# Cross-attention with the values stationary and the probabilities streamed

## What was changed

`vo` keeps only the values. In the new `values(v)`, `vo` of one head (77 context tokens by 64) is stationary and 256 tokens of `pT` stream; the two heads of a pair go to PSUM partitions 0 to 63 and 64 to 127, so the result is already transposed and ScalarE copies it, not yet divided, into `o2T`. The denominators come from products of `pT` with constant columns (`den_cols`, 32 wide, four partition groups of one bank). One reciprocal of 256 columns per sequence follows, further products with `rec_rows` spread it to all 128 partitions (`spread`), and VectorE multiplies `o2T` in place (`divide`). For the first three sequences of a group the projection moves to the head of the sequence, `first_queries` moves between the two spreading steps, and the order of VectorE and ScalarE follows. The diff, cut to its core:

```diff
@@ -52,10 +52,12 @@
 
 
 
-A_ORDER = (["S0", "S1", "S2", "S3", "S4", "S5", "XN3", "O0", "S6", "S7", "O1", "O2", "O3"]
+A_ORDER = (["S0", "S1", "S2", "S3", "O0", "S4", "S5", "XN3", "O1", "S6", "S7", "O2", "O3"]
            + ["XN2'", "Q0'", "Q1'", "Q2'", "Q3'", "NM'"])
-D_ORDER = ([f"PV{v}" for v in range(8)] + ["PROJ'", "X2a", "LOG"] + [f"MAX{m}'" for m in range(8)]
+D_EARLY = (["PROJ'", "DEN", "LOG", "REC0", "REC1", "REC2", "REC3", "X2a"] + [f"MAX{m}'" for m in range(8)]
            + ["RANK"])
+D_LATE = (["DEN", "LOG", "REC0", "REC1", "PROJ'", "REC2", "REC3", "X2a"] + [f"MAX{m}'" for m in range(8)]
+          + ["RANK"])
 A_END, D_END = ["XN3."], ["LOG.", "RANK."]
 PAIRS = B // 2
 A_FIRST = (["CTX.0"] + [f"{name}.{i + (name == 'CTX')}" for i in range(PAIRS)
...
@@ -455,16 +464,25 @@
                 s.done(nc.gpsimd.iota(id_all[32 * q:32 * (q + 1), :, :], pattern=[[N, B], [-SHIFT, 2]], base=q + SHIFT,
                                       channel_multiplier=WS))
             s.done(nc.gpsimd.memset(no_id[:], B * N))
-            nc.gpsimd.memset(vo[:], 1.0).then_inc(constants, 1)
+            s.done(nc.gpsimd.memset(den_cols[:], 0.0))
+            for w in range(4):
+                s.done(nc.gpsimd.memset(den_cols[:, w, 8 * w:8 * w + 8], 1.0))
+            s.done(nc.gpsimd.memset(rec_rows[:], 0.0))
+            for g in range(4):
+                s.done(nc.gpsimd.affine_select(out=rec_rows[:, :, g % 2 * D2:(g % 2 + 1) * D2],
+                                               in_=rec_rows[:, :, g % 2 * D2:(g % 2 + 1) * D2],
+                                               compare_op=ALU.not_equal, fill=1.0, base=-32 * g,
+                                               pattern=[[-8, 4], [0, D2]], channel_multiplier=1))
+            nc.gpsimd.memset(vo[:], 0.0).then_inc(constants, 1)
             pool.wait_ge(constants, 3)
 
             def product_of(n, i, query, probabilities):
                 make_product(pool, nc.gpsimd.tensor_tensor, n, i, query, probabilities,
                              lambda ins: then(pool, ins, product, product_count(n, i)))
 
-            def add_projection_bias(j, b, loads):
-                pool.wait_ge(tile_in[b % 2], loads)
-                then(pool, nc.gpsimd.tensor_tensor(xb[:, b % 2], xb[:, b % 2],
+            def add_projection_bias(j):
+                pool.wait_ge(tile_in[j % 2], 32 * (j // 2 + 1))
+                then(pool, nc.gpsimd.tensor_tensor(xb[:, j % 2], xb[:, j % 2],
                                                    bproj_b[:].unsqueeze(1).to_broadcast([P, 2, C]), ALU.add),
                      xb_biased, j + 1)
 
...
@@ -954,16 +979,18 @@
             tt, reduce = nc.vector.tensor_tensor, nc.vector.tensor_reduce
             over_experts = [P, 2, E]
 
-            def head_outputs(u, j, b, last):
-
-                ps, value = full(f"PV{u}", j, b, last)
-                ps = ps.rearrange("p (h c) -> p h c", h=4)
-                if u >= 4 and u % 2 == 0:
-
-                    dve.wait_ge(a_full, A(f"O{u // 2 - 2}", j, b, last)[0] + 1)
-                s.done(nc.vector.reciprocal(rden[:], ps[:, :, D2]))
-                then(dve, tt(o2[:, u // 2 % 2, u % 2, :].rearrange("p (h d) -> p h d", h=4),
-                             ps[:, :, 0:D2], rden[:].unsqueeze(2).to_broadcast([P, 4, D2]), ALU.mult), d_done, value)
+            def reciprocals(j, b, last):
+
+                ps, value = full("DEN", j, b, last)
+                then(dve, nc.vector.reciprocal(rec[:], ps[:, 0:2 * P]), d_done, value)
+
+            def divide(r, j, b, last):
+
+                dve.wait_ge(a_done, A(f"O{r // 2 * 2 + 1}", j, b, last)[0] + A_BANKS + 1)
+                ps, value = full(f"REC{r}", j, b, last)
+                u = r // 2 * 4 + r % 2
+                mine = o2T[:, u:u + 3:2, :]
+                then(dve, tt(mine, ps.rearrange("p (u n) -> p u n", u=2), mine, ALU.mult), d_done, value)
 
             def residual2(half, g, j, b, last):
 
...
@@ -1023,6 +1050,8 @@
                     j = g * GB + b
                     first = g == 0 and b == 0
                     last = not more and b == GB - 1
+                    if b < GB - 1:
+                        start_sequence(j, b)
                     if more and b == 0 and g == 0:
                         norm1_stats(n)
                         norm1(n)
...
@@ -1033,7 +1062,6 @@
                     if more and b == 2:
                         window_total(n)
                     for u in range(CH):
-                        head_outputs(u, j, b, last)
                         if more and b == 0 and u >= 1:
                             for part in QKV_PARTS[u]:
                                 window_qkv(n, *part)
...
@@ -1045,27 +1073,34 @@
                             sum_values(n, 0)
                         if more and b == 3 and u in (1, 3, 5):
                             sum_values(n, 5 + u // 2)
-                    if not last:
-                        start_sequence(j, b)
                     if more and b == 0:
                         sum_scores(n, 0)
                     if more and b == 1:
                         sum_scores(n, 7)
                     if more and b == 2:
                         sum_values(n, 1)
-                    residual2(0, g, j, b, last)
+                    reciprocals(j, b, last)
                     if first:
 
                         ps, value = full("LOG", j, b)
                         then(dve, nc.vector.memset(idle[:], 0.0), d_done, value)
                     else:
                         logits("LOG", j, b, last)
+                    if b < GB - 1:
+                        split_queries(j, b)
+                    divide(0, j, b, last)
+                    divide(1, j, b, last)
+                    if more and b == GB - 1:
+                        start_sequence(j, b)
+                    divide(2, j, b, last)
+                    divide(3, j, b, last)
+                    residual2(0, g, j, b, last)
                     if not more and b < 2:
                         nc.vector.memset(xs[:, 2 * b], 0.0)
                         nc.vector.memset(xs[:, 2 * b + 1], 0.0)
                     if more and b == 1:
                         window_scale(n)
-                    if not last:
+                    if more and b == GB - 1:
                         split_queries(j, b)
                     if more and b == 0:
                         sum_scores(n, 1)
...
@@ -1319,8 +1354,8 @@
 
                 ps = freeD("X2a", j, b, last)
                 for u in range(CH):
-                    if u % 2 == 0:
-                        take_a(f"O{u // 2}", j, b, last)
+                    if u % 4 < 2:
+                        pe.wait_ge(d_done, Dd(f"REC{u // 4 * 2 + u % 2}", j, b, last)[0] + D_BANKS + 1)
                     ins = mm(ps[:, 0:C], o2T[:, u, 0:P], wo[:, u, :], start=u == 0, stop=u == CH - 1)
                 ins.then_inc(d_full, 1)
 
...
@@ -1381,28 +1416,45 @@
                             score_products(w, i)
                             score_shifts(w, i)
 
+                    def denominators(w):
+
+                        ps = freeD("DEN", j, b, last)
+                        for g in range(4):
+                            ins = mm(ps[32 * g:32 * (g + 1), 0:N], den_cols[:, w, :],
+                                     pT[:, (2 * w + g % 2) % 4, g // 2 * N:(g // 2 + 1) * N], start=w == 0, stop=w == 3)
+                        if w == 3:
+                            ins.then_inc(d_full, 1)
+
                     def values(v):
 
-                        w, t = v // 2, v % 2
+                        w, i = v // 2, v % 2
                         if v == 0:
                             pe.wait_ge(v_in, (j + 1) * 16)
-                        take_a(f"S{2 * w + 1}", j, b, last)
-                        ps = freeD(f"PV{v}", j, b, last)
-                        for m in range(4):
-                            ins = mm(ps[:, m * P:(m + 1) * P],
-                                     pT[:, (2 * w + m % 2) % 4, (m // 2) * N + t * P:(m // 2) * N + (t + 1) * P],
-                                     vo[:, 4 * w + m, :], start=True, stop=True)
-                        ins.then_inc(d_full, 1)
-
-                    def turn_output2(m):
-                        pe.wait_ge(d_done, Dd(f"PV{2 * m + 1}", j, b, last)[0] + D_BANKS + 1)
-                        ps = freeA(f"O{m}", j, b, last)
-                        for u in range(2):
-                            for t in range(2):
-                                ins = nc.tensor.transpose(ps[:, (2 * u + t) * P:(2 * u + t + 1) * P],
-                                                          o2[:, m % 2, t, u * P:(u + 1) * P], ident[:])
-                        ins.then_inc(a_full, 1)
-
+                        if i == 0:
+                            take_a(f"S{2 * w + 1}", j, b, last)
+                            denominators(w)
+                        ps = freeA(f"O{w}", j, b, last)
+                        for m in range(2):
```

(99 more changed lines are left out.)

## What the kernel has to compute

```python
def _L0_xattn_ref(x, context, Wq, Wk, Wv, Wo, bo):
    ...
    sim = jnp.einsum('bhid,bhjd->bhij', q, k) * SCALE
    attn = jax.nn.softmax(sim, axis=-1)
    out = jnp.einsum('bhij,bhjd->bhid', attn, v)
    out = out.transpose(0, 2, 1, 3).reshape(B, Nq, INNER_DIM)
    return out @ Wo + bo
...
x = x + _L0_xattn_ref(_layernorm(x, axis=-1), ctx_768, L0_xattn_Wq, L0_xattn_Wk, L0_xattn_Wv, L0_xattn_Wo, L0_xattn_bo)
```

## The kernel as it stood

| what | before |
|---|---|
| time, median of 3 | 1220.26 us (1219.96 to 1222.94) |
| the profiled execution's own time | 1214.85 us |
| its span | 1213.1 us |
| TensorE products busy | 1087.2 us (90%) |
| VectorE busy | 837.9 us (69%) |
| ScalarE busy | 585.7 us (48%) |
| GpSimd busy | 628.3 us (52%) |

### Its profile

The page is one execution under the profiler, slowest core; times in us unless marked ns, Lnnn a source line. Parts: engine busy times, 40 slices in busy tenths (PEclk is TensorE's granted clock), DMA queues, the critical chain, the costliest instruction groups (busy, mean ns, idle before and its releaser), DMA issues. The chain is left out here.

```text
span 1213.1 us, 21281 instructions
## 1 busy us (share of the span) xinstructions
PE 1087.2 (90%) x7718; PEld 906.2 (75%) x7718; DVE 837.9 (69%) x1517; ACT 585.7 (48%) x1000; POOL 628.3 (52%) x526
## 2 busy tenths in 40 slices
PE   4999699999999989998999999915999999999887
PEld 2655457777777777686777888815999999998665
DVE  4699447778648877558785444444889878888774
ACT  1254423545515445423554544405666766666553
POOL 6249207667537684567584233223355655555342
PEclk9999899999999999999999999966999999999999
DMA  8533301111120111201111211029456766566670
GB/s 190 151 125 123 101 21 46 48 31 39 36 67 17 44 26 48 53 13 31 38 38 39 48 48 40 19 79 307 182 214 231 265 218 233 220 254 234 239 256 10
DMA packets 94020, 134.09 MB, mean 111 GB/s; under 512 B 40929, under 2 KB 75444, under 8 KB 88029
## 3 DMA queue, kind: packets, MB, share of 16 engines
q1 hardware_dynamic: 78813, 111.68, 28.0%
q0 software_dynamic: 15104, 21.06, 6.3%
HBM read 111.50 MB, written 23.91 MB: 112 GB/s over the span
## 5 line engine op out<-in xcount | busy, mean ns | idle before, releaser
L1797 DVE TENSOR_TENSOR wlow<-wraw,whigh 128x2048 fp32r<-128x2048 f32 x69 | 158.2, 2292 | 6.6 <-ACT whigh L1895 6.6
L2009 PE MATMUL psH<-xhigh,whigh 128*128 128x256 f32 x512 | 145.7, 285 | 3.0 <-DVE wlow L1797 1.5
L2009 PE MATMUL psH<-xlow,whigh 128*128 128x256 f32 x512 | 143.9, 281 | 0.0
L2009 PE MATMUL psH<-xhigh,wlow 128*128 128x256 f32 x512 | 143.9, 281 | 0.0
L1895 ACT ACTIVATE whigh<-wraw 128x2048 fp32r<-128x2048 f32 x69 | 132.3, 1918 | 21.7 <-DMA wraw<-in_L_ffn_w 21.7
L1392 PEld LDWEIGHTS psD<-vo,pT 128*128 128x128 f32 x1024 | 123.9, 192 | 23.8 <-issue 20.1
L1392 PE MATMUL psD<-vo,pT 128*128 128x128 f32 x1024 | 134.1, 278 | 6.6 <-issue 4.9
L1675 POOL TENSOR_TENSOR idle<-e_less 128x1 f32<-128x1 f32 x42 | 49.6, 1181 | 169.0 <-DMA ids_now<-ids 90.2
L746 ACT ACTIVATE pT<-psA 77x512 f32<-77x512 f32 x128 | 76.0, 593 | 71.4 <-PE psA L1374 68.9
L702 ACT ACTIVATE o2T<-psA 128x512 f32<-128x512 f32 x64 | 38.2, 597 | 141.7 <-PE psA L1402 141.2
L474 POOL TENSOR_TENSOR ve<-mv,eps 128x2 f32<-128x2 f32 x32 | 6.2, 195 | 188.3 <-DVE mv L986 120.2
(11 more groups left out here) (268 smaller groups left out, 2870.8 us busy)
## 6 DMA issues: line engine op xcount, KB each, us to landing
wraw<-in_L_ffn_w SPq DMA_DIRECT2D x69, 1024.0 KB, 7.6
tokens<-out_rows POOLq DMA_DIRECT2D x32, 256.0 KB, 6.4
kT<-k_cols SPq DMA_DIRECT2D x16, 308.0 KB, 2.8
vo<-v_rows SPq DMA_DIRECT2D x16, 308.0 KB
xb<-in_x SPq DMA_DIRECT2D x32, 128.0 KB
b2s<-in_L_ffn_b SPq DMA_DIRECT2D x23, 128.0 KB
k_cols<-qT SPq DMA_DIRECT2D x4, 616.0 KB
v_rows<-pT SPq DMA_DIRECT2D x4, 616.0 KB
```

Of the source, the lines that this page charges most:

```text
L1797: tt(wlow[k][:, i, :], wraw[k][:, i, :], whigh[par][:, i, :].bitcast(F32), ALU.subtract)\
L2009: ins = mm(psH[:, q % 2 * PAIR + c, part, :], lhs, rhs, start=i == 0, stop=i == len(passes) - 1)
```

## Expected

TensorE was taken as the bound between about 120 and 775 us. Some 33 us saved on its work and most of 10.3 us of projection waits, less some 20 us of new waits, gave net about 24: 1196 us, between 1160 and 1235.

## Measured

Run time went up by 10.8%.

The changed kernel took 1350.51 us (median of 4 runs, 1350.17 to 1356.73) against 1220.11 us before (median of 4): a ratio of 1.1083, 95% interval 1.1060 to 1.1106. It is 130 us slower. The forecast had been 1196 us.

What follows compares the result with a forecast made beforehand.

Steps and rivals of the forecast that it cites:

- What bounds the stretch: Between about 120 and 775 us TensorE bounds the kernel; its time per sequence and new waits in its queue count.
- TensorE's saving: Per sequence, products and transposes of 9.3 us give way to 16 steps costing 7.2 us: 2.1 us saved, some 33 in 16.
- The projection's wait: The projection, now at the head of the sequence, loses most of its 10.3 us of waiting.
- The failing step: TensorE's wait for the 256-column reciprocal on VectorE: 1.5 us in twelve sequences, less in the last four, some 20 us.
- The rival that was named: Column strips do not overlap on TensorE: 16.2 us against 9.3 a sequence, near 1320 us; slower by any way 0.26.
- the other terms of the forecast: Most of the projection's 10.3 us of waiting gained, some 20 us of waits for the reciprocal charged.
- the groups of four serial: Milder form of the strip rival: only the denominators' quads run serially on TensorE, kernel near 1270 us; no own chance.

## Review

### Why the prediction was wrong

It forecast 1196 us, 24 us faster; the kernel became 130 us slower.

**What bounds the stretch.** The forecast took TensorE as the bound of the 16 sequences and added up its work. That held before (576.1 of 615.2 us busy). After the change TensorE stood idle for 145.9 of 743.1 us, and what VectorE had to finish first decided.

**TensorE's saving: right in kind, mis-sized.** That products in column strips run side by side was right for the values and denominators; the spreading products, counted as strips too, stand in two row halves and also ran side by side. The forecast charged 0.45 us for every pair or quad; measured were 0.57 us for four denominators, 0.51 for a pair of values, 0.53 for a pair of spreading products. So 8.5 us a sequence replace 9.3, and the saving is 13 us in all instead of 33; by the busy time of a late sequence, which fell from 33.24 to 32.83 us, it is only 7. The Trainium skill, "TensorEngine Tiling (Array Packing)", section Key Properties, states that different tiles can load weights and multiply in parallel; this trace agrees, with four products in 0.57 us where one of 256 columns costs about 0.47.

**The projection's wait.** The window attention's projection was to lose most of its 10.3 us of waiting by standing at the head of the sequence. It fell to 3.8 us.

**The failing step: 20 us for the wait for the reciprocal.** The forecast saw that in nine sequences a window sum (a reduction of 2.29 us by which VectorE works on the window attention of the next group) can stand ahead of the reciprocal of the denominators, and charged 1.5 us for each of twelve sequences. The nine places were right, the price was not: in these nine sequences TensorE waited 4.0 to 12.5 us before it could spread the reciprocals, 68 us together, and over all 16 sequences 75.7 us. The forecast counted the sum's own length and not when the sum can start. Each sum needs a product from GpSimd that takes 4.0 to 4.5 us, so VectorE stood still in front of a sum with the finished denominators behind it. In the second sequence of the second group the denominators were ready near 452 us and the reciprocal began at 464.76; TensorE waited 12.45 us. The kernel before already showed the time: the last sum of that sequence started 24.0 us into it, 25.5 us after the change. But nothing that TensorE needed soon stood behind it then, and VectorE, with divisions to do in between, did not wait for GpSimd (0.3 us before eight such sums, 11.5 us after the change).

This is the largest single cause of the loss, and the runs show it. With the one sum that stands directly ahead of the reciprocal moved behind the divisions, and nothing else changed, the kernel took 1309.7 us, 41 us less, and the wait before the spreading fell by the same 41 us, to 34.2. With two more sums of the second sequence of a group and one of the third moved too, it took 1296.8 us, 54 us less. The kernel before, given only the sums ahead of its last division, went from 1220.2 to 1243.1 us.

**The clock, left out of the forecast.** Behind each of the nine long waits the granted clock was 0.50 (1.2 GHz), and two pairs of spreading products took 2.08 us instead of 1.13. TensorE's busy time in the stretch of the 16 sequences rose by 21 us, although at a granted clock of 1.00 a sequence became 0.4 us cheaper in busy time, 7 us in 16; an estimate from the two is 28 us for the lower clock. The strips are not to blame: from 775 to 905 us, with the strips in use and short waits, the granted clock was 1.00. The Trainium skill, "TensorE: Matmul & The Clock Gate", section "Why this matters for your kernels", advises against idle gaps between bursts of matmuls because the clock falls back; the trace agrees, with a granted clock of 0.50 behind the gap of 12.45 us.

**The lost cover elsewhere, not in the forecast.** In late sequences with no window work one sequence takes 36.6 us instead of 34.4. TensorE's idle time in it rose from 1.2 to 3.8 us, and its busy time fell by 0.4. The waits there are now 0.43 us for the reciprocal, 0.87 for the division, 1.12 before the score products for the maxima and 0.64 before the transposes of the normalised rows; the kernel before had one wait of 0.6 us in their place. Over 16 sequences 2.2 us are some 35 us, nearly half of the 77 us that stay when the sums are moved; that is an account from the traces and not a run of its own. Undoing the early place of the projection and the first queries brought the wait before the maxima from 41.2 to 6.2 us, but opened others, and cost 21 us. The new chain (denominators, reciprocal, spreading, division, output product) seems to have more places to cover than TensorE has independent work; that is read from these two orders and not shown by itself.

**The rival that was named.** The forecast's way to a slower kernel was that column strips do not overlap. They do; the kernel became slower by the waits: 20 us were charged for those before the reciprocal, and TensorE's idle time in the sequences grew by 107 us. The two times given for that rival were also added up too low: 16.2 instead of 9.3 us a sequence is 110 us in 16, which with the other terms of the forecast gives some 1340 us and not 1320, and with only the groups of four serial some 1280 and not 1270.

What stays open: why 77 us remain when the sums are moved, and whether some order wins them back. In the stretch of the sequences 59.4 us of the rest are idle and 15.2 busy time, and 16.4 us of it fall on the very first sequence (76.1 us instead of 59.7); how it divides between window work ahead of the maxima, the lost cover and the clock no run shows. With the window work between the divisions and the maxima, and those sums, moved behind the maxima, the kernel took 1367.5 us: the wait before the maxima went from 41.2 to 3.3 us, and 96.3 us of waiting appeared before the ranking products.

### What to carry to other kernels

Before an operation that the busiest engine needs is put at the end of another engine's list, read what stands ahead of it there, when that ends in the trace and what it itself waits for: the price is the end of that chain, not the length of the instruction ahead. Here eight short divisions spread over a loop, covered by the next products, were cheaper than one long chain behind the loop, even though the chain took less TensorE time. And a gap can be paid a second time, in the clock behind it: each of the nine waits of 4.0 to 12.5 us was.

### What the runs showed of the hardware

With 256 streamed columns of 32-bit data, a pair of strips of 64 columns took 0.51 us and four strips of 32 columns 0.57 us. A pair of row halves took 0.43 to 0.49 us (score products) or 0.53 us (spreading products), so column strips and row halves cost about the same here. A reciprocal of 256 columns in 128 partitions, read from PSUM, took 1.76 us in each of its 16 runs, 6.9 ns a column, whereas a product of 512 columns read from PSUM took 0.69 us.
